# Rope attention: the output projection in pieces through one unused bank, one block or row tile per head slot

## The reference, cut to the sublayer that the change touches

A decoder of two layers: causal attention, cross attention and a feed-forward part, then rope attention, an expert part and a 4-bit feed-forward part, each with a residual sum and a layer norm behind it.

## Time and profile before

| | |
|---|---|
| time, median of 3 runs | 2927.84 us (2920.91 to 2944.01) |
| time of the profiled execution | 2921.26 us |
| its span | 2919.5 us |
| PE busy | 2273.0 us (78%) |
| DVE busy | 1583.5 us (54%) |
| ACT busy | 955.2 us (33%) |
| POOL busy | 531.2 us (18%) |
| PE in 1320 to 1360 us, around the first burst | busy 28.55 of 40 us, granted clock 0.78 |

### The profile page before, as it was taken

One profiled execution on the slowest core, in us unless ns is written; L12 is line 12 of the kernel. 1 busy time (PEld: TensorE's weight loads), 2 busy tenths in 40 slices (PEclk: granted clock), 3 DMA queues, 4 the chain that ended last, 5 costly groups with the idle time before them and its releaser, 6 DMA issues. The chain is left out here.

```text
span 2919.5 us, 44461 instructions
## 1 busy us (share of the span) xinstructions
PE 2273.0 (78%) x15813; PEld 1195.7 (41%) x15813; DVE 1583.5 (54%) x2873; ACT 955.2 (33%) x1810; POOL 531.2 (18%) x439
## 2 busy tenths in 40 slices
PE   4788887499508982766667586999999999999994
PEld 2455554055304441333334364444444444444442
DVE  4566665588657766456656255344354444444423
ACT  2355556166425552143446124111111111111110
POOL 2011442311103000132334131000011000010002
PEclk8899987599759995777676798999999999999997
DMA  4332340532042002111111400210101010100001
GB/s 97 113 99 70 92 131 31 137 66 45 1 180 108 0 1 75 37 43 32 52 38 39 177 2 1 87 43 1 43 0 43 0 43 0 43 0 0 0 0 58
DMA packets 113950, 147.96 MB, mean 51 GB/s; under 512 B 28176, under 2 KB 79504, under 8 KB 112272
## 3 DMA queue, kind: packets, MB, share of 16 engines
q1 hardware_dynamic: 101520, 125.08, 14.0%
q10 hardware_dynamic: 9216, 12.59, 1.5%
q0 software_dynamic: 3072, 8.41, 0.8%
HBM read 110.66 MB, written 35.05 MB: 50 GB/s over the span
## 5 line engine op out<-in xcount | busy, mean ns | idle before, releaser
L1033 PE MATMUL bank<-xt_hi,w 128*128 x2048 | 632.9, 386 | 43.1 <-POOL w L2383 37.8
L2309 DVE SCALAR_TENSOR_TENSOR inner<-bank,gelu 128x512 f32<-128x512 f32 x128 | 88.5, 692 | 595.8 <-PE bank L1033 595.8
L1033 PE MATMUL bank<-xt_lo,w 128*128 x1024 | 395.4, 386 | 0.0
L2246 PE MATMUL bank<-w,inner_part 128*128 128x512 f16 x1536 | 342.0, 379 | 0.0
L872 ACT ACTIVATE p_exp<-bank 128x512 f32<-128x512 f32 (+4 forms) x512 | 271.2, 530 | 201.7 <-PE bank L772 99.8
L1033 PEld LDWEIGHTS bank<-xt_hi,w 128*128 128x128 f16 x2048 | 203.5, 99 | 296.4 <-issue 62.9
L930 DVE TENSOR_REDUCE top<-bank 128x1 f32<-128x512 f32 (+5 forms) x512 | 263.0, 544 | 101.9 <-PE bank L807 94.2
L2276 ACT ACTIVATE gelu<-bank 128x512 f32<-128x512 f32 x128 | 76.4, 597 | 693.2 <-PE bank L1033 693.0
L997 POOL TENSOR_TENSOR p_lo<-p_exp,p_hi 128x512 f16<-128x512 f32 (+1 forms) x160 | 190.5, 1191 | 577.3 <-ACT p_hi L872 505.8
L872 ACT ACTIVATE p_hi<-bank 128x512 f16<-128x512 f32 (+4 forms) x512 | 273.4, 534 | 0.0
L2383 POOL TENSOR_TENSOR w<-code,s_lo 128x768 f16 x56 | 100.4, 1815 | 845.1 <-DVE w L2353 845.1
(11 more groups left out here) (238 smaller groups left out, 4053.8 us busy)
## 6 DMA issues: line engine op xcount, KB each, us to landing
q_stack<-qk_parts_hi SPq DMA_DIRECT2D x64, 128.0 KB, 2.3
qk_parts_hi<-qk_part SPq DMA_DIRECT2D x48, 128.0 KB, 1.9
qk_parts_lo<-qk_part SPq DMA_DIRECT2D x48, 128.0 KB, 1.8
raw<-in_x_t SPq DMA_DIRECT2D x16, 256.0 KB, 4.1
k_stack<-qk_parts_hi SPq DMA_DIRECT2D x32, 128.0 KB, 3.0
q_stack<-qk_parts_lo SPq DMA_DIRECT2D x32, 128.0 KB, 2.8
x<-in_x SPq DMA_DIRECT2D x4, 1024.0 KB, 7.7
raw<-in_ctx ACTq DMA_DIRECT2D x16, 256.0 KB, 2.9
```

The costliest lines, as they stand in the source:

```text
L1033: last = nc.tensor.matmul(out, lhs(a, c), rhs(b, c), start=(c == 0 and n == 0), stop=(c == chunks - 1 and n == 2 and not more))
L2246: last = nc.tensor.matmul(core.psum[4 + t][:], part[p][n][:, t * P:(t + 1) * P], w[j][n % 2][q][:, (4 + n // 2) * GROUP:(5 + n // 2) * GROUP],
L2309: nc.vector.scalar_tensor_tensor(inner[n % 2][:], core.psum[2 * (n % 2) + 1][:], H_SCALE / W_SCALE, gelu[n % 2][:], ALU.mult, ALU.mult).th ...
```

```diff
--- before.py
+++ after.py
@@ -719,6 +719,8 @@
 
     aside = lambda name: extra.get(name, no_extra)
 
+    during = lambda name: finish.get(name, no_extra)
+
     on = lambda u: 0 <= u < U
     preparing = lambda step: step < U and prepare["per_head"]
     halves = lambda n: (range(0, (n + 1) // 2), range((n + 1) // 2, n))
@@ -822,6 +824,7 @@
                         max_scores(m, h, ring_use(m, h, half), group_halves[part])
                     if part == 0 and preparing(step):
                         prepare["tensor"](pe, step, i, j, HU * step + h, part_bank)
+                    during("tensor_slot")(pe, step, h, part)
                 if on(c) and not (c == 0 and isinstance(h, int) and h == 0):
                     values(*before(c, h), 1 - j)
 
@@ -880,6 +883,7 @@
                     prepare["scalar"](act, step, i, j, HU * step + h, part_bank)
                 if on(step - 2):
                     exps(step - 2, h, j, tile_halves[1])
+                during("scalar_slot")(act, step, h)
                 aside("scalar_slot")(act, step, i, j)
 
             for step in range(U + 2):
@@ -935,7 +939,9 @@
                 h, half = 2 * i + j, half_of(i)
                 m, c = step - 1, step - 2
                 first = c == 0 and isinstance(h, int)
+                during("vector_first")(dve, step, h)
                 if on(c) and not (first and h < 2):
+                    during("before_normalise")(dve, *before(c, h, 2))
                     normalise(*before(c, h, 2), j)
                 if on(m):
                     maxima(m, h, ring_use(m, h, half), group_halves[0])
@@ -947,6 +953,7 @@
                     split_lo(HU * c + h, j)
                 if preparing(step) and "vector_late" in prepare:
                     prepare["vector_late"](dve, step, i, j)
+                during("vector_slot")(dve, step, h)
                 aside("vector_slot")(dve, step, i, j)
 
             def end_half(step, half):
@@ -978,8 +985,8 @@
                 end_half(step, 0)
                 pairs(dve, step, 2, slot)
                 end_half(step, 1)
-            normalise(U - 1, HU - 2, 0)
-            normalise(U - 1, HU - 1, 1)
+            for h in (HU - 2, HU - 1):
+                normalise(U - 1, h, h % 2)
             finish["vector"](dve, U - 1)
             aside("vector_end")(dve)
 
@@ -1035,7 +1042,7 @@
     return last
 
 
-def output_projection(core, cfg, wo, ot, bias=None, loaded=None):
+def output_projection(core, cfg, wo, ot, loaded=None):
 
 
     nc = core.nc
@@ -1081,11 +1088,6 @@
             dve.wait_ge(hi_done, DC * b + c + 1)
             nc.vector.tensor_tensor(ot[1][:, c * S:(c + 1) * S], core.psum[c][:], ot[0][:, c * S:(c + 1) * S],
                                     ALU.subtract).then_inc(lo_done, 1)
-        if bias is not None:
-            for t in range(TB):
-                xt = core.x[:, (b * TB + t) * D:(b * TB + t + 1) * D]
-                nc.vector.tensor_tensor(xt, xt, bias[:], ALU.add).then_inc(core.bias_added, 1)
-            dve.wait_ge(core.bias_added, TB * (b + 1))
         if loaded is not None:
             dve.wait_ge(loaded, 16 * (b + 1))
         for t in range(TB):
@@ -1095,6 +1097,134 @@
         dve.wait_ge(added, TB * (b + 1))
 
     return dict(tensor=tensor, scalar=scalar, vector=vector)
+
+
+class SpreadProjection:
+
+
+
+
+    FLIPS, OUTS = {0: (-1, 2), 1: (-1, 3), 2: (-1, 6), 3: (0, 2)}, 3
+
+    def __init__(self, core, cfg, wo, ot, bias, bank):
+        self.core, self.cfg, self.wo, self.ot, self.bias, self.bank = core, cfg, wo, ot, bias, bank
+        self.flipped, self.hi_done, self.lo_done, self.product_done, self.added = (
+            core.sem(n) for n in ("o_flipped", "ot_hi_done", "ot_lo_done", "out_done", "out_added"))
+
+    def flip_at(self, step, h):
+
+        for c, (late, slot) in self.FLIPS.items():
+            b, odd = divmod(step - 4 - late, 2)
+            if h == slot and not odd and 0 <= b < NB:
+                return (b, c) if (b, c) != (NB - 1, 3) else None
+
+    def out_at(self, step, h):
+        b, odd = divmod(step - 4, 2)
+        return (b, h - self.OUTS) if not odd and 0 <= b < NB - 1 and 0 <= h - self.OUTS < TB else None
+
+    def x(self, b, t):
+        return self.core.x[:, (b * TB + t) * D:(b * TB + t + 1) * D]
+
+    def flip(self, pe, b, c):
+        core, heads = self.core, D // self.cfg.dv
+        pe.wait_ge(core.o_done, heads * b + heads // DC * (c + 1) + 2)
+        pe.wait_ge(self.lo_done, DC * b + c) if c else pe.wait_ge(self.added, TB * b)
+        for t in range(TB):
+            last = core.nc.tensor.transpose(self.bank[:, t * P:(t + 1) * P], core.o[:, t * D + c * P:t * D + (c + 1) * P],
+                                            core.ident[:])
+        last.then_inc(self.flipped, 1)
+
+    def out(self, pe, b, t, bank, chunks):
+        for c in chunks:
+            for n, (p, q) in enumerate(PARTS3):
+                last = self.core.nc.tensor.matmul(bank[:], self.ot[p][:, c * S + t * P:c * S + (t + 1) * P],
+                                                  self.wo[q][:, c * D:(c + 1) * D], start=(c == 0 and n == 0),
+                                                  stop=(c == DC - 1 and n == 2))
+        return last
+
+    def tensor_slot(self, pe, step, h, part):
+        flip, out = self.flip_at(step, h), self.out_at(step, h)
+        if flip and part == 0:
+            self.flip(pe, *flip)
+        if out and part == 0:
+            b, t = out
+            pe.wait_ge(self.lo_done, DC * (b + 1)) if t == 0 else pe.wait_ge(self.added, TB * b + t)
+            self.out(pe, b, t, self.bank, range(0, DC // 2))
+        if out and part == 1:
+            self.out(pe, *out, self.bank, range(DC // 2, DC)).then_inc(self.product_done, 1)
+
+    def hi(self, act, b, c):
+        if b and c == 0:
+            act.wait_ge(self.product_done, TB * b)
+        act.wait_ge(self.flipped, DC * b + c + 1)
+        self.core.nc.scalar.copy(self.ot[0][:, c * S:(c + 1) * S], self.bank[:]).then_inc(self.hi_done, 1)
+
+    def lo(self, dve, b, c):
+        dve.wait_ge(self.hi_done, DC * b + c + 1)
+        self.core.nc.vector.tensor_tensor(self.ot[1][:, c * S:(c + 1) * S], self.bank[:], self.ot[0][:, c * S:(c + 1) * S],
+                                          ALU.subtract).then_inc(self.lo_done, 1)
+
+    def add_bias(self, dve, b, t):
+        self.core.nc.vector.tensor_tensor(self.x(b, t), self.x(b, t), self.bias[:], ALU.add).then_inc(self.core.bias_added, 1)
+
+    def add(self, dve, b, t, bank):
+        dve.wait_ge(self.core.bias_added, TB * b + t + 1)
+        dve.wait_ge(self.product_done, TB * b + t + 1)
+        self.core.nc.vector.tensor_tensor(self.x(b, t), bank[:], self.x(b, t), ALU.add).then_inc(self.added, 1)
+
+    def scalar_slot(self, act, step, h):
+        flip = self.flip_at(step, h)
+        if flip:
+            self.hi(act, *flip)
+
+    def vector_first(self, dve, step, h):
+        out = self.out_at(step, h - 1)
+        if out:
+            self.add(dve, *out, self.bank)
+
+    def vector_slot(self, dve, step, h):
+        flip, out = self.flip_at(step, h), self.out_at(step, h)
+        if flip:
+            self.lo(dve, *flip)
+        if out:
+            self.add_bias(dve, *out)
+
+    def before_normalise(self, dve, u, h):
+
+        b, c = u // 2, u % 2 * 2 + h // (DC)
+        if b and h % DC == 0:
+            dve.wait_ge(self.flipped, DC * (b - 1) + c + 1)
+
+    def tensor(self, pe, u):
+        if u < self.cfg.units - 1:
+            return
+        core, b = self.core, NB - 1
+        self.flip(pe, b, DC - 1)
+        pe.wait_ge(core.exp_done, core.exps_before_finish(u))
+        pe.wait_ge(core.part_free, core.parts_before_finish(u))
+        pe.wait_ge(self.lo_done, DC * (b + 1))
+        for t in range(TB):
+            self.out(pe, b, t, core.psum[t], range(DC)).then_inc(self.product_done, 1)
+        pe.wait_ge(self.added, TB * (b + 1))
+
+    def scalar(self, act, u):
+        if u == self.cfg.units - 1:
+            self.hi(act, NB - 1, DC - 1)
+
+    def vector(self, dve, u):
+        if u < self.cfg.units - 1:
+            return
+        self.lo(dve, NB - 1, DC - 1)
+        for t in range(TB):
+            self.add_bias(dve, NB - 1, t)
+        for t in range(TB):
+            self.add(dve, NB - 1, t, self.core.psum[t])
+        dve.wait_ge(self.added, TB * NB)
+
+    def parts(self):
+        return dict(tensor=self.tensor, scalar=self.scalar, vector=self.vector, tensor_slot=self.tensor_slot,
+                    scalar_slot=self.scalar_slot, vector_first=self.vector_first, vector_slot=self.vector_slot,
+                    before_normalise=self.before_normalise)
 
 
 def stack_loads(core, cfg, q_stack, k_stack, scratch_hi, scratch_lo):
@@ -1819,7 +1949,7 @@
                   lambda u, t, h: (u // 2 * 2 + t) * VT + (u % 2) * HU * (DH + 1) + h * (DH + 1),
                   dict(per_head=True, loads=6, parts=4, unrolled=True, tensor=tensor, scalar=scalar, vector=vector,
```

(2 more changed lines are left out.)

## The result

| | before | changed |
|---|---|---|
| median of 9 runs | 2929.89 us (2920.91 to 2944.01) | 2903.82 us (2894.07 to 2914.21) |
| ratio, 95% interval | | 0.9907 (0.9888 to 0.9926) |
| span of the profiled execution | 2919.5 us | 2897.5 us |
| PE busy | 2273.0 us | 2260.1 us |
| DVE busy | 1583.5 us | 1576.7 us |

The kernel got faster by 26 us, 0.9%. The engines executed nearly the same instructions.

A forecast was written before the change was run, and what follows sets the result against it. The rope attention loop was taken as filled by no single engine, with engines waiting for one another and bursts stopping it; 3 x 11 + 3, about 35 us saved, gave 2893 us, range 2866 to 2920.

The forecast's parts named there:

- forecast of 11 us a batch: Rope attention, batches 0 to 2: near 21 us of burst removed, about 10 us put back, leaving 11 us for each.
- The removed time: Burst block of batches 0 to 2: 17.8 us and about 3 of 4.1 us of waiting go, near 21 us each.
- The put-back: Burst work returning in the slots: half of the PE work put on the path, about 10 us a batch.
- PE's idle share, 36%: Loop behind the first burst: PE idle for 15.5 of 43 us, though four slots carry all the products.
- The 3 us of waiting: Ahead of a burst: about 3 of the 4.1 us PE waits for exponentials would go, for batches 0 to 2.
- DVE's sums as lying on the loop: Rope attention slots: DVE's splits, bias sums and sums, about 8 us, lie on the loop too.
- The last batch: 3 us forecast: Last burst: it loses three of its four flips with their copies, some 3 us.
- strongest counter-case: Products all at lower clock, none hidden: adds 11 us a batch, about 2960 us; slower by over 1% given 0.08.

## Why the prediction was right in the sum, and where its terms were wrong

**The main cause.** The kernel got faster because the rope attention no longer stops for the output projection of batches 0 and 1. Before, each of these bursts made one slot of the loop 20.8 us long (from the start of one head's split `p_lo` to that of the next); with the pieces in the slots, the same slot takes 2.2 to 2.3 us, and 18.6 us are gone. The work comes back in the other slots of that step (5.1 us for batch 0 and 6.8 us for batch 1) and as flips in the step ahead (2.7 and 1.1 us). The 15.6 us of PE's work came back as 7.8 to 7.9 us, since PE had idle time there: in the part of step 4 behind the burst's slot PE had been busy for 26.6 of 41.2 us. What is left is 10.8 and 10.7 us. With the flips alone in the slots and the products left in bursts, the ratio to before was 1.0001, so the products bring the gain.

**Where the sum was luck.** The forecast of 11 us a batch was 21 us removed and 10 us put back; measured were 18.6 us removed and 7.8 to 7.9 us put back, flips included. Both terms were too large by over 2 us, and the errors cancel. The removed time counted 3 of the 4.1 us that PE waits for exponentials ahead of the first burst. That wait belongs to the loop and stayed: the slot that holds it took 5.89 us before and after. The put-back was a guess, half of PE's work.

**The step that failed: batch 2 counted like the two others.** The prediction read PE's idle share, 36%, in a stretch where the projection of later units still runs, and gave 11 us to each of three batches. Batch 2's products fall into step 8, where no unit is projected any more. There the heads follow each other in 2 to 3.5 us and wait little. The part behind the burst's slot, before the change, in step 4 and in step 8 (length, then busy time of PE, PEld, DVE, ACT and POOL, and granted clock):

```profile
1360.94:1402.09 41.15, 26.59 (x261) 15.15 (x262) 25.11 (x58) 17.51 (x36) 14.67 (x15) 0.72 0.15 44
1568.27:1585.52 17.25, 14.98 (x203) 9.50 (x203) 14.00 (x37) 14.16 (x28) 8.08 (x8) 0.55 0.02 4
```

In step 8 PE, DVE and ACT were each busy for over 80% of that part, which left PE 2.3 us of idle time for about 10 us of products (48 at 0.21 us). Part of PE's share there is the low clock, 0.55, so the idle time alone does not explain the growth. The 3 us of waiting were not there either: ahead of this burst PE waited 0.52 us. The burst's slot lost 16.2 us, the other seven slots grew by 11.6 us, from 17.3 to 28.9 us, and the flips in step 7 cost 2.0 us, so 2.6 us remain. With batch 2 alone put back to a burst, steps 7 and 8 took 74.8 us, against 71.6 us: the whole spreading of batch 2 is worth 3.2 us.

**What the growth in step 8 is made of.** Two things. First, one bank: a half product, the scores, two exponentials, the split, the bias sum and the sum that empties the bank followed one another in a ring of 5.05 us a slot. With two banks by turns the slot fell to 3.96 us and step 8 by 3.1 us; with the bias sums taken out of the ring it fell to 4.32 us and step 8 by 3.0 us. Second, PE's own work: with two banks PE ran without a pause in these slots of 3.96 us, at a granted clock of 1.00, where slots of about 2.2 us had stood before, and step 8 still took 28.5 us. The prediction had named DVE's sums as lying on the loop, but had priced the put-back as half of PE's time.

**What the put-back in steps 4 and 6 is made of.** This is shown in part. Of the 5.1 and 6.8 us, 2.9 and 3.9 us fall on one slot of each step, which had taken 2.23 us before and took 5.14 and 6.13 us after the change. Taking the bias sums out of the slots brought it to 4.70 us in both steps, and made step 6 shorter by 2.9 us and step 4 by 0.8 us. With two thirds of the matmuls left out, steps 4, 6 and 8 fell by 0.3, 3.2 and 3.1 us only, of 6.8 us of matmuls each. In step 4 that does not say what the products cost, since the granted clock fell with them from 0.85 to 0.75 and one slot got longer. Two banks were not tried in these steps.

**The last batch: 3 us forecast, -1.2 us measured.** The tail, all that stands behind the last head's split, lost three flips and 3.6 us, about as forecast. But these flips went into step 9 and made it 4.8 us longer, and the prediction counted them as free. With the flips alone in the slots step 9 took the same 21.15 us, so it is the flips that cost there. The changed kernel's timeline shows a wait that they bring, in a slot that grew from 1.95 to 4.23 us:

```profile
1563.72 1.08 PE L1133 MATMUL bank<-ident,o 128*128 128x128 f32 x4 [1.57 <-DVE ot L1164]
1565.36 0.59 ACT L875 ACTIVATE p_exp<-bank 90x512 f32<-90x512 f32 x1 [1.70 <-PE bank L774]
```

The second flip waits 1.57 us until DVE has split the first one out of the only bank; the next scores stand behind it on PE, and ACT waits 1.70 us for them. No run took this apart.

**The clock did not go the way of the other side.** The prediction's strongest counter-case was that all products run at the lower clock. Rows show the reverse where the products are: the granted clock rose from 0.75 to 0.85 in step 4, from 0.75 to 0.81 in step 6 and from 0.74 to 0.88 in step 8, and most products ran 0.21 us a matmul. From step 3 to the tail PE's busy time fell by 11.0 us for nearly the same matmuls, and its idle time by 11.9 us. So the gain of 22.9 us is not all waiting that went; how much of the 11.0 us lay on the path was not separated.

In all, 3 x 11 + 3 = 36 us, forecast as about 35, became 10.8 + 10.7 + 2.6 - 1.2 = 22.9 us in the profiles and 26 us in the medians.

## What to carry to other kernels

Work moved out of a burst is cheap only where the engine it needs is idle in the very step that receives it: read the busy share of each receiving step, with its granted clock, and the last steps of a pipeline above all, where part of the load has run out. A wait in front of a burst goes away with it only if the loop doesn't have the same wait without the burst. A single buffer through which pieces go, one per slot, ties the slot to the whole chain that empties it; list that chain (here product, exponentials, split, bias sum, sum) and take out of it what can be done earlier, such as a bias sum. What is moved ahead "for nothing" has a price too: the flips cost what they saved.

## What the runs showed of the hardware that was not expected

More matmuls made other matmuls faster. The projection of a unit in step 4 (12 matmuls of 512 columns) ran behind a product piece in the changed kernel; PE's timeline shows its first row and the piece behind it:

```profile
1351.90 0.38 PE L1040 MATMUL bank<-xt_hi,wqk 128*128 128x512 f16 x1
...
1354.49 1.46 PE L1140 MATMUL bank<-wout,ot 128*128 128x512 f16 x6
```

With two thirds of the products' matmuls left out, the same projection:

```profile
1366.36 0.63 PE L1040 MATMUL bank<-xt_hi,wqk 128*128 128x512 f16 x1
1366.79 0.63 PE L1040 MATMUL bank<-xt_lo,wqk 128*128 128x512 f16 x1
...
1370.32 0.59 PE L1141 MATMUL bank<-wout,ot 128*128 128x512 f16 x2
```

Ahead of it PE had worked for 4.3 us on product pieces in the first and for 1.7 us in the second. It took 2.6 us in the first (1351.90 to 1354.49), all at 0.21 to 0.22 us a matmul, the 2.4 GHz level, and 4.0 us in the second (1366.36 to 1370.32), which begins at 0.43 us a matmul, the 1.2 GHz level. The granted clock of the step was 0.85 and 0.75. The slot with this projection took 8.16 us with all terms and 8.23 us with a third of them. So the products paid for a part of themselves, and leaving out 6.8 us of matmuls in this step saved 0.3 us. The Trainium skill (TensorE: Matmul & The Clock Gate, section What's actually happening) states that the default clock is the throttled one and that activity of PE releases it; these rows agree.
